# GpSimd adds the second half of the squares of h ahead of the second norm's epsilon and power

## The edit

In GpSimd's loop body, `add_squares(p.back(2), 1)` now stands ahead of `rstd_of_x1(p.back(3))` instead of behind it. The operations, their operands and their waits are the same. The start of the kernel, before the loop, is unchanged.

```diff
@@ def iteration(p), GpSimd
                 add_value_bias(p.back(4))
                 rstd_of_y(p.back(5))
                 add_squares(p.back(2), 0)
+                add_squares(p.back(2), 1)
                 rstd_of_x1(p.back(3))
-                add_squares(p.back(2), 1)
                 total_squares(p.back(2))
                 weigh_nodes(p.back(1))
                 weigh(p.back(4))
```

## The computation

```python
def hypergraph_conv(x, adj, W, b):
    H = (adj != 0)
    w = adj.reshape(N, -1)[:, :C]                   # first row of adj
    xw = einsum('ncd,hd->nch', x, W)
    Dn = 1 / einsum('nce,ne->nc', H, w)             # 0 where the sum is not positive
    Be = 1 / H.sum(axis=1)
    m = Be[:, :, None] * einsum('nce,nch->neh', H, xw)
    return Dn[:, :, None] * einsum('nce,neh->nch', H, m) + b

h = layer_norm(relu(hypergraph_conv(x, adj, W1, b1)), gamma, beta)   # 512 wide: first norm
x1 = _layernorm(x + hypergraph_conv(h, adj, W2, b2) + x)             # second norm
weight = adj * exp(query(x1) @ key(x1).T)
y = _layernorm(x1 + (weight / weight.sum(axis=2)) @ value(x1))       # third norm
```

## Baseline

| what | value |
|---|---|
| time, median of 2 runs | 513.56 us (512.48 to 514.63) |
| the profiled execution: time / span | 510.67 us / 507.8 us |
| TensorE matmul busy | 464.4 us, 91% of the span |
| TensorE weight load busy | 444.1 us, 87% |
| VectorE / GpSimd / ScalarE busy | 346.8 (68%) / 312.1 (61%) / 285.9 us (56%) |
| mean granted TensorE clock | 0.981 |
| store of dn to landing, reload of dn_rows to landing (medians) | 2.9 us, 4.4 us |

### Its profile

How to read it: one execution, slowest core, us unless ns; L and a number is a source line. 1 busy time by engine, 2 the same in 40 slices (tenths; PEclk the granted TensorE clock), 3 DMA queues, 4 the chain that set the end, 5 groups by cost and what they waited for, 6 DMA issues and landing times. The chain is left out here.

```text
span 507.8 us, 11905 instructions
## 1 busy us (share of the span) xinstructions
PE 464.4 (91%) x3510; PEld 444.1 (87%) x3510; DVE 346.8 (68%) x1108; ACT 285.9 (56%) x617; POOL 312.1 (61%) x527
## 2 busy tenths in 40 slices
PE   8579999999999999999999999999999999999862
PEld 7569999999999999999999999999999999998752
DVE  4463677777767677777677777776767777776651
ACT  2352566665555666565556665655566656555533
POOL 2236576666667766666677666666776666666542
PEclk9797999999999999999999999999999999999997
DMA  5520233321233332112333232123323221112001
GB/s 166 168 43 21 52 74 74 55 64 35 70 74 74 72 72 52 37 60 69 72 72 72 72 52 48 46 71 72 72 72 72 52 41 57 63 43 41 23 21 42
DMA packets 28974, 31.87 MB, mean 63 GB/s; under 512 B 7440, under 2 KB 19984, under 8 KB 28944
## 3 DMA queue, kind: packets, MB, share of 16 engines
q1 hardware_dynamic: 28800, 31.51, 25.6%
q10 hardware_dynamic: 144, 0.01, 0.0%
HBM read 23.08 MB, written 8.42 MB: 62 GB/s over the span
## 5 line engine op out<-in xcount | busy, mean ns | idle before, releaser
L1038 POOL TENSOR_TENSOR x_bv<-x,bv_rows 128x512 f32<-128x512 f32 x32 | 41.0, 1280 | 83.2 <-DVE y_pre L885 83.2
L781 DVE TENSOR_TENSOR h_lo<-h,h_hi 128x512 fp32r<-128x512 f32 x64 | 71.7, 1120 | 19.6 <-DVE ln_stats L821 9.0
L305 PE MATMUL b_out<-sx_hi,w1T_hi 128*128 128x256 f32 x256 | 75.6, 295 | 4.1 <-DVE sx_lo L774 3.8
L305 PE MATMUL b_p<-w2c_hi,h_hi 128*128 128x258 f32 x256 | 75.9, 297 | 0.0
L306 PE MATMUL b_out<-sx_lo,w1T_hi 128*128 128x256 f32 x256 | 73.0, 285 | 0.0
L307 PE MATMUL b_out<-sx_hi,w1T_lo 128*128 128x256 f32 x256 | 73.0, 285 | 0.0
L306 PE MATMUL b_p<-w2c_lo,h_hi 128*128 128x258 f32 x256 | 73.0, 285 | 0.0
L307 PE MATMUL b_p<-w2c_hi,h_lo 128*128 128x258 f32 x256 | 72.8, 284 | 0.0
L565 ACT ACTIVATE sx_hi<-b_out 128x512 fp32r<-128x512 f32 x32 | 19.1, 597 | 83.2 <-PE b_out L365 83.2
L576 ACT ACTIVATE h<-b_out,cols 128x256 f32<-128x256 f32 x128 | 53.0, 467 | 8.7 <-PE b_out L307 8.3
L305 PEld LDWEIGHTS b_out<-sx_hi,w1T_hi 128*128 128x128 f32 x256 | 49.5, 193 | 5.4 <-issue 5.4
(11 more groups left out here) (115 smaller groups left out, 1339.6 us busy)
## 6 DMA issues: line engine op xcount, KB each, us to landing
x_in<-in_x_dram SPq DMA_DIRECT2D x32, 256.0 KB, 4.4
out_dram<-y SPq DMA_DIRECT2D x32, 256.0 KB, 2.0
adj_in<-in_adj_dram SPq DMA_DIRECT2D x32, 128.0 KB, 4.3
dn_rows<-dn_dram SPq DMA_DIRECT2D x32, 128.0 KB, 4.4
adjT<-in_adj_dram SPq DMA_DIRECT2D x32, 128.0 KB, 4.1
w2T<-in_w_dram SPq DMA_DIRECT2D x1, 512.0 KB, 3.6
w1T<-in_w_dram SPq DMA_DIRECT2D x2, 256.0 KB, 5.3
dn_dram<-dn_col SPq DMA_DIRECT2D x32, 1.0 KB, 2.9
```

The lines of the kernel that those rows point to most:

```text
L305: pe.matmul(psum, hi, r_hi, start=start, stop=False)
L781: dve.tensor_tensor(h_lo[:, j * HALF:(j + 1) * HALF, :], h[:, j * HALF:(j + 1) * HALF, :], h_hi[:, j * HALF:(j + 1) * HALF, :].bitcast(F32 ...
L1038: pool.tensor_tensor(x1_bv[:, :, :], x1[:, :, :], bv_rows[:, :].unsqueeze(1).to_broadcast([P, G, D]), ALU.add).then_inc(x1_bv_ready, 1)
```

## Expected

The prediction took TensorE to bound the steady part; 28 passes, each about 0.65 to 0.75 us shorter, give 18 to 21 us, less a little for shifting waits: 513.6 - 18 = 495.5 us, range 488 to 505.

## On the chip

The kernel now needs 4.1% less time.

| | before | after |
|---|---|---|
| time, median of 2 runs | 513.56 us (512.48 to 514.63) | 492.63 us (491.49 to 493.78) |
| the profiled execution: time / span | 510.67 / 507.8 us | 491.49 / 489.0 us |
| mean granted TensorE clock | 0.981 | 0.981 |
| TensorE weight load, matmul busy | 444.1, 464.4 us | 442.4, 456.5 us |
| GpSimd / VectorE busy | 312.1 / 346.8 us | 322.0 / 360.1 us |

The ratio is 0.9593 (95% interval 0.9464 to 0.9722): the kernel is faster by 4.1%, 20.9 us. In the later comparison of the experiments the kernel before had a median of 511.79 us.

What follows compares the result with a forecast made beforehand.

Steps and rivals of the forecast that it cites:

- TensorE bounds the steady part: TensorE runs almost without a gap through its products in each 14.45 us pass, then stops twice, 0.62 and 0.17 us.
- Both waits count: TensorE's weight load idles 0.62 us for GpSimd's total of squares and 0.17 us for a_mat, computed straight behind it.
- the addition fits into: GpSimd's second addition of squares, 0.74 us, would run 272.17 to 272.91, nearly all in its 0.85 us idle time.
- so the power moves by 0.1 us at most: On GpSimd, VectorE's moments of u land at 272.87, the addition ends at 272.91, so the power is barely delayed.
- The node sums at 275.75 instead of 276.50: TensorE's node sums start earlier because a_mat ends near 275.6 instead of 276.45; the rest of the pass follows.
- x1 isn't needed until later: x1, which follows the second norm's power, is needed only by the transposes after TensorE's node sums.
- The sum: The period falls by about 0.65 to 0.75 us; times 28 passes, 18 to 21 us for the run.
- less a little for waits that shift: A small unsized deduction from the 18 to 21 us gain over the run, for waits that move elsewhere.
- The way to no gain: dn's store and broadcast reload, typically 4.4 us, lands later in shorter passes, holding a_mat; time about 511 us; within 2%: 0.18.

## Afterwards

### Why the prediction was right

The main cause of the measured outcome: GpSimd's total of the squares ends 0.82 us earlier in a pass and a_mat behind it 0.74 us, and TensorE, which ran almost without a gap for the rest of the pass, no longer stops for the total, and in most passes stops for a_mat only about 0.1 us. Its weight load waited 0.62 us for the total and 0.17 us for a_mat in a pass of about 14.5 us; after the change the wait for the total, 16.8 us in 29 places over the run before, is no longer in the profile. The time came from GpSimd's own idle time: it had waited 27.0 us in 31 places for VectorE's moments of u, in the steady passes read with the addition ready behind, and after the change 1.5 us in one place. With an extra addition of 0.75 us put ahead of the total, the changed kernel took 511.4 us beside 511.8 us before; with the same addition where GpSimd idles it took 490.9 us.

- **"TensorE bounds the steady part."** Right. Between 200 and 400 us its weight load was busy 184.88 us before and 194.25 us after, while VectorE and GpSimd, both busier after, had idle time to spare. GpSimd's amount of work is not a bound: the kernel with an extra addition in its idle time lost nothing.
- **Both waits count, as a_mat comes straight behind the total.** Right. With TensorE's two steps exchanged in the kernel before, the wait for the total was gone, but the one for a_mat grew to 1.44 us a pass and the kernel took 533.6 us.
- **"the addition fits into" 0.74 us, "so the power moves by 0.1 us at most."** This step, about the power of the second norm, missed by little. The two additions took 1.88 us together, not 1.47: the second took 1.20 us beside VectorE's subtraction `h_lo`. The moments of u ended at 264.63 and the epsilon started at 265.03, 0.40 us behind them, where it had been 0.15 us before; the power is late by about 0.25 us. That the total still started early enough, at 274.21 on the clock of before (forecast: near 274.0), is why the sum held. A second error of the other sign paid most of that back, by luck: `sq_sum` took 0.73 us, where the 0.89 us of the kernel before had been counted. So it ended at 274.94, as forecast (274.9), and `a_mat`, which took 0.80 us instead of 0.73, at 275.71 instead of 275.6.
- **The node sums at 275.75 instead of 276.50.** Right: 275.75 by the comparison of the two timelines.
- **x1 isn't needed until later.** Right, though its two instructions grew from 1.04 to 1.47 us: they ended at 267.61, ahead of the transposes' weight load at 268.40. Even with the power moved behind the total, x1's transposes showed no wait in the passes read.
- **The sum, 28 passes of 0.65 to 0.75 us, 18 to 21 us, "less a little for waits that shift".** Right in its size. From the fourth `a_mat` to the last are 28 passes. They took 464.23 - 57.88 = 406.35 us before and 445.89 - 59.13 = 386.76 us after, 14.51 and 13.81 us a pass, so 0.70 us less a pass and 19.6 us in all. The way up to the fourth `a_mat` took 1.25 us longer after the change and the end 0.46 us less, which gives the 18.8 us between the two profiled spans. The medians of two runs each lie 20.9 us apart; with spreads of 2.2 and 2.3 us between the two runs, the 2.1 us of difference say nothing. The point, 495.5 us, was 2.9 us too high, because it took the low end of the sum, 18 us, for the waits that shift: that is 0.8 us less than the profiled spans gained.
- **The way to no gain, dn's reload landing late.** It came about only in part. The reload grew from 4.4 to 4.7 us in the median and from 5.1 to 5.3 us at most, and 7 starts of `a_mat` in the run are put down to it (16.7 us of GpSimd's idle time), as against 3 before (12.6 us). At the four that came in addition TensorE's weight load for the node sums stood 1.01, 0.40, 0.42 and 0.51 us, where about 0.1 us was usual after the change and the first of them had 0.27 us before: by an estimate from these rows some 1.8 us of the run. In the other steady passes `a_mat` followed the total almost directly.

### What to carry to other kernels

When the busiest engine stops in each pass for a small operation of another, look at what stands ahead of that operation in its engine's own order: an instruction waiting there for something unrelated holds it back, and a ready operation moved into that idle time is nearly free. Count such a gain only to the point where the next operand comes in, here a_mat right behind the total; beyond it, an earlier total brought nothing (with the total moved ahead of the second norm's power as well, the kernel took 495.5 us). The same extra work put once on the path and once into idle time tells position from amount in two runs.

### What the runs showed of the hardware

In the passes read, large GpSimd and VectorE instructions with their tiles in SBUF took turns where they overlapped, rather than ran side by side. In the kernel after, the two additions of a pass read one by one, and then `h_lo` of an early pass with no GpSimd instruction beside it:

```profile
263.20 0.73 POOL L997 TENSOR_TENSOR sum<-h_sq 128x256 f32<-128x256 f32 x1
```

```profile
263.88 1.20 POOL L997 TENSOR_TENSOR sum<-h_sq 128x256 f32<-128x256 f32 x1
```

```profile
35.81 0.69 DVE L781 TENSOR_TENSOR h_lo<-h,h_hi 128x512 fp32r<-128x512 f32 x1 [0.29 <-ACT h_hi L584]
```

`h_lo`, a VectorE subtraction of two tiles in SBUF, ran from 263.29 to 264.48, 1.19 us instead of those 0.69. The first addition had started before it and took its usual 0.73 us; the second, queued behind, ended 0.60 us after `h_lo`, having taken 0.47 us longer. The Trainium skill, "SBUF — State Buffer", section "Who interferes with whom", says that the port pair shared by VectorE and GpSimd is the only cause of contention and an exclusive lock, and that a VectorE instruction with two SBUF inputs contends with a GpSimd instruction that reads SBUF. By that rule `h_lo` waits for the first addition and the second addition for `h_lo`, and the trace agrees: `h_lo` ended 0.55 us after the first addition, and the second addition 0.60 us after `h_lo`.

VectorE's x (128x256, one tile in SBUF to another) shows the same from the other side. Its group of instructions, before and after (busy us, mean ns of one, idle time before it):

```profile
L859 DVE TENSOR_SCALAR x<-u,ln_mv,ln_rstd 128x256 f32<-128x256 f32 x64 | 33.2, 558 | 11.7 <-POOL ln_rstd L1019 11.7
```

```profile
L859 DVE TENSOR_SCALAR x<-u,ln_mv,ln_rstd 128x256 f32<-128x256 f32 x64 | 44.6, 736 | 19.5 <-POOL ln_rstd L1019 19.5
```

The mean of one rose from 558 to 736 ns, for the same instruction on the same data, as now both of its instructions in a pass started while a GpSimd instruction ran (`sq_sum`, `a_mat`), where before only the first did; 0.18 us times 64 is 11.4 of the 13.3 us by which VectorE became busier. None of this was isolated in a run of its own, so the turns are read from the timelines, not shown by an experiment.
